# Layer-0 experts in 36 tiles of 128 slots in place of 48 tiles of 96, with one chain of scatters

**Trace summary.** The page is one execution under the profiler, slowest core; times in us unless marked ns, Lnnn a source line. Parts: engine busy times, 40 slices in busy tenths (PEclk is TensorE's granted clock), DMA queues, the critical chain, the costliest instruction groups (busy, mean ns, idle before and its releaser), DMA issues.

```text
span 577.3 us, 11050 instructions
## 1 busy us (share of the span) xinstructions
PE 475.2 (82%) x3602; PEld 398.4 (69%) x3602; DVE 379.4 (66%) x1179; ACT 227.9 (39%) x492; POOL 309.7 (54%) x379
## 2 busy tenths in 40 slices
PE   5999999998787658556563447899999999999993
PEld 2766677767667457445453135899999999999883
DVE  2668999969844313112217677798989888897653
ACT  1146544413202211111211034566767666666341
POOL 5378765633127777777777455354546444434321
PEclk9899998959569968667877598999999999999998
DMA  6225961101135966566644433000000000000000
GB/s 207 80 83 181 313 202 41 41 19 44 41 107 163 242 153 168 128 148 158 147 68 43 93 114 111 1 2 19 1 20 3 20 12 9 20 1 20 1 18 20
DMA packets 34663, 47.13 MB, mean 82 GB/s; under 512 B 6741, under 2 KB 28466, under 8 KB 34610
## 3 DMA queue, kind: packets, MB, share of 16 engines
q1 hardware_dynamic: 25650, 35.59, 19.5%
q0 software_dynamic: 7680, 10.33, 10.5%
q10 hardware_dynamic: 1280, 0.55, 0.3%
HBM read 32.52 MB, written 13.92 MB: 80 GB/s over the span
## 4 chain that ended last, share of the span: by engine, by line
PE 40%; DMA 17%; issue 7%; DVE 4%; POOL 3%; ACT 1%; SPq 1%; POOLq 0%; DVEq 0%; ACTq 0%
PE bank L98 8%; PE bank L100 7%; PE bank L99 7%; DMA sum_scratch<-y_b,give 6%; DMA sum_scratch<-y_a,give 5%; DMA sum_scratch<-x_all,give 3%; PE bank L1297 3%; DMA late<-sum_scratch 2%; PE bank L1262 2%; PE bank L1313 2%; PE bank L1212 2%; PE bank L1305 1%; PE bank L1276 1%; DVE delta L1933 1%; PE bank L1112 1%
## 5 line engine op out<-in xcount | busy, mean ns | idle before, releaser
L631 POOL TENSOR_TENSOR act_low<-act,act_high 128x256 fp32r<-128x256 f32 x64 | 47.0, 737 | 85.7 <-ACT act_high L881 85.6
L98 PE MATMUL bank<-hT,gu_all_cut 128*128 128x256 f32 x256 | 74.0, 289 | 0.1
L99 PE MATMUL bank<-hT_low,gu_all_cut 128*128 128x256 f32 x256 | 71.8, 280 | 0.0
L1933 DVE SCALAR_TENSOR_TENSOR delta<-bank,share_c,delta 128x256 f32<-128x256 f32 x112 | 48.7, 476 | 21.0 <-PE bank L100 21.0
L100 PE MATMUL bank<-hT,late_cut 128*128 128x256 f32 x192 | 53.6, 279 | 0.0
L621 POOL TENSOR_TENSOR prob<-prob,rden 128x512 f32<-128x512 f32 x32 | 33.4, 1044 | 33.4 <-DVE rden L1847 29.4
L98 PEld LDWEIGHTS bank<-hT,gu_all_cut 128*128 128x128 f32 x256 | 48.1, 188 | 1.5 <-issue 1.3
L99 PEld LDWEIGHTS bank<-hT_low,gu_all_cut 128*128 128x128 f32 x256 | 48.2, 188 | 0.0
L876 ACT ACTIVATE silu<-bank 128x256 f32<-128x256 f32 x64 | 24.6, 384 | 51.0 <-PE bank L100 50.7
L98 PE MATMUL bank<-down_all_cut,act_high 128*128 128x256 f32 x128 | 40.0, 312 | 5.3 <-DVE delta L1933 5.3
L1212 PE MATMUL bank<-xbT,late 128*96 128x96 f32 x256 | 35.9, 325 | 7.6 <-DVE xbT L1761 6.9
(11 more groups left out here) (243 smaller groups left out, 1384.9 us busy)
## 6 DMA issues: line engine op xcount, KB each, us to landing
late<-in_gu SPq DMA_DIRECT2D x8, 768.0 KB, 5.2
late<-in_down SPq DMA_DIRECT2D x8, 384.0 KB, 5.1
x_all<-in_gu SPq DMA_DIRECT2D x4, 768.0 KB, 5.1
sum_scratch<-zrow SPq DMA_DIRECT2D x18, 128.0 KB, 1.9
x_all<-in_x SPq DMA_DIRECT2D x8, 256.0 KB, 2.9
sum_scratch<-x_all SPq DMA_DIRECT2D x8, 256.0 KB, 2.2
rows_scratch<-h_rows SPq DMA_DIRECT2D x8, 256.0 KB, 2.2
gu_all<-in_gu SPq DMA_DIRECT2D x8, 256.0 KB, 5.8
```

The source lines that it names most:

```text
L98: pe.matmul(out, left[0].bitcast(F32R), right[0].bitcast(F32R), start=start, stop=False)
L99: pe.matmul(out, left[0].bitcast(F32R), right[1].bitcast(F32R), start=False, stop=False)
L631: pool.tensor_tensor(act1_low[e % 2][:].bitcast(F32R), act1[e % 2][:], act1_high[e % 2][:], ALU.subtract)\
L1933: ins = dve.scalar_tensor_tensor(o_rows[:, j, :], banks[7][:, D * j:D * j + D], share_c[:, j, e:e + 1], before, ALU.mult, ALU.add)
```

**Old kernel.**

| what | value |
|---|---|
| median of 3 runs | 581.94 us |
| the profiled execution, its span | 579.25 us, 577.3 us |
| busy share PE, DVE, ACT, POOL | 82%, 66%, 39%, 54% |
| GpSimd scatter, `sum_scratch<-y_a` / `y_b` / `x_all` | 16 each, median 4.4 / 3.5 / 3.4 us from issue to landing |
| GpSimd gather, `xb_a` / `xb_b` | 16 each, median 2.9 / 3.0 us from issue to landing |
| weight loads of the experts, `late<-in_gu`, 768 KB | 8, median 5.2 us to landing |
| first and last scatter issued | 183.78 us, 321.42 us |
| first read of the sums by layer 1 issued | 325.1 us |

**Task.**

```python
pos = jnp.sum(jnp.cumsum(oh, axis=0) * oh, axis=-1) - 1      # place in the expert
valid = pos < CAP                                            # CAP = 96
xb = jnp.zeros((E, CAP + 1, H), x.dtype).at[flat_e, pos_c].set(x[tok])
gu = jnp.einsum('ech,eoh->eco', xb[:, :CAP], gate_up_proj)   # H = 256, 2 * 96 outputs
g, u = jnp.split(gu, 2, axis=-1)
out = jnp.einsum('eci,ehi->ech', silu(g) * u, down_proj)
y = out[flat_e, jnp.minimum(pos_c, CAP - 1)]
final = jnp.zeros_like(x).at[tok].add(y * w[:, None])        # weighted sum by token
```

**Modification.** The 4 x 96 = 384 slots of a group are cut into 3 tiles of 128 rows in place of 4 of 96, so gathers, transposes, weighting and scatters go by 36 tiles. The matmuls of gate and up stay by expert; those of down are cut into 8 parts a group in place of 4. A tile holds rows of two experts, so the two sums are the two halves of one tensor, for even and odd experts, and a row's index chooses the half. All 36 scatters stand in one chain: each waits for the landing of the one before it. GpSimd alternates one scatter and one gather. Loops are written out. The tables of the routing are 128 slots by 36 tiles in place of 96 by 48, and the 18 clears of the sums are 3 larger ones.

```diff
-            def add(i, h, experts):
-                q = TURN * i + h
-                hold(pool, S["give_set"], q + 1)
-                for e in experts:
-                    c, n = e // 2, e % 2
-                    hold(pool, S["yv_set" if e < 2 else "ya_set"], 2 * q + n + 1)
-                    hold(pool, S[f"scatter{c}"], 16 * ((EPG // 2) * q + n))
-                    pool.indirect_dma_start(sums_d[c], bass.IndirectOffsetOnAxis(ap=give[h][:, e:e + 1], axis=0),
-                                            y[h][:, e, :], None, compute_op=ALU.add).then_inc(S[f"scatter{c}"], 16)
+            def add(q, n):
+                h, tile = q % TURN, TPG * q + n
+                c = 0
+                at_least(pool, S["give_set"], q + 1)
+                if n < 2:
+                    at_least(pool, S["yv_set"], 2 * q + n + 1)
+                else:
+                    at_least(pool, S["ya_set"], q + 1)
+                at_least(pool, S["scatter0"], 16 * tile)
+                pool.indirect_dma_start(sums_d[c], bass.IndirectOffsetOnAxis(ap=give[h][:, n:n + 1], axis=0),
+                                        y[h][:, n, :], None, compute_op=ALU.add).then_inc(S[f"scatter{c}"], 16)
...
-            def experts(i, h, last=False):
-                for part in ((0, 2), (1, 3)):
-                    add(i, h, part)
-                    if not last:
-                        fetch(i + 1, h, part)
...
+            for q in range(QG):
+                for n in range(TPG):
+                    add(q, n)
+                    if q + TURN < QG:
+                        fetch(q + TURN, n)
...
-                for e in range(EPG):
-                    if e % 2 == 0:
-                        at_least(pe, S["act0_set"], 2 * q + e // 2 + 1)
-                        at_least(pe, S["ya_set" if e else "yv_set"], 2 * q)
-                    mm = pe.matmul(banks[4 + e // 2][0:CAP, D * (e % 2):D * (e % 2) + D], act0[:, e, :],
-                                   down0[h][:, e, :], start=True, stop=True)
+                for n, parts in enumerate(TILE_PARTS):
+                    at_least(pe, S["act0_set"], 2 * q + (1 if n == 0 else 2))
...
+                    for row, e, first, count in parts:
+                        mm = pe.matmul(banks[4 + n // 2][row:row + count, D * (n % 2):D * (n % 2) + D],
+                                       act0[:, e, first:first + count], down0[h][:, e, :], start=True, stop=True)
```

More of the change, by code:

```diff
@@ L24 @@
 QG = NEW // EPG
+TPG = EPG * CAP // P
+NT = QG * TPG
 TURN = 3
@@ L34 @@
 DEPTH0 = 9
+TILE_PARTS = (((0, 0, 0, 64), (64, 0, 64, 32), (96, 1, 0, 32)), ((0, 1, 32, 64), (64, 2, 0, 64)),
+              ((0, 2, 64, 32), (32, 3, 0, 32), (64, 3, 32, 64)))
 SCORE0_BANK = (2, 0, 5, 3)
@@ L59, in constants @@
     c[:, C_HEAD8:C_HEAD8 + 8] = p[:, None] // DH == np.arange(8)
-    c[:, C_SLOTE:C_SLOTE + EPG * EPG] = np.eye(EPG).reshape(-1)
+    for n in range(TPG):
+        c[:, C_SLOTE + EPG * n:C_SLOTE + EPG * n + EPG] = ((P * n + p) // CAP)[:, None] == np.arange(EPG)
+        c[:, C_SLOTE + EPG * TPG + n] = PADROWS * ((P * n + p) // CAP % 2)
     c[:, C_PAD] = TOKENS + P + p
@@ L64, in constants @@
     c[:, C_E8:C_E8 + E1] = np.arange(E1)
-    c[:, C_NKEY:C_NKEY + NEW] = -KEYS * np.arange(NEW)
+    c[:, C_NKEY:C_NKEY + NEW] = -CAP * np.arange(NEW)
     c[:, C_TILE:C_TILE + BATCH * ST] = 1 + np.arange(BATCH * ST)
@@ L142, in build @@
         rows_d = nc.dram_tensor("rows_scratch", (PADROWS, ROW), F32, kind="Internal").ap()
-        sums_d = [nc.dram_tensor(f"sum{k}_scratch", (PADROWS, D), F32, kind="Internal").ap() for k in range(2)]
+        sums_d = [nc.dram_tensor(f"sum{k}_scratch", (2 * PADROWS, D), F32, kind="Internal").ap() for k in range(1)]
         out_v = out.rearrange("(b j p) d -> b p j d", j=ST, p=P)
@@ L146, in build @@
         rows_v = rows_d[0:TOKENS, :].rearrange("(b j p) d -> b p j d", j=ST, p=P)
-        sums_v = [s[0:TOKENS, :].rearrange("(b j p) d -> b p j d", j=ST, p=P) for s in sums_d]
+        sums_v = [s[n:n + TOKENS, :].rearrange("(b j p) d -> b p j d", j=ST, p=P) for s in sums_d for n in (0, PADROWS)]
         x_all = sb("x_all", [P, BATCH * ST, D])
@@ L223, in build @@
         low_b, high_b = (sb(n, [P, ST, TOPK], BF16) for n in ("low_b", "high_b"))
[L224 to L227, removed]
+        slot_low = sb("slot_low", [P, NT])
+        empty, second = (sb(n, [P, NT]) for n in ("empty", "second"))
+        slot_f = sb("slot_f", [P, NT])
+        slot_i, slot_g = (sb(n, [P, NT], U32) for n in ("slot_i", "slot_g"))
         zrow = sb("zrow", [P, ROW])
-        take = [sb(f"take{h}", [CAP, EPG], U32) for h in range(TURN)]
-        give = [sb(f"give{h}", [CAP, EPG], U32) for h in range(TURN)]
+        take = [sb(f"take{h}", [P, TPG], U32) for h in range(TURN)]
+        give = [sb(f"give{h}", [P, TPG], U32) for h in range(TURN)]
         NG, ND, NX = KC * EPG * 2 * INTER0, EPG * D, EPG * ROW
@@ L238, in build @@
         y_b = sb("y_b", [P, ND])
-        hot_low = y_b[:].bitcast(BF16)[:, 0:ST * CAP * TOPK].rearrange("p (j c k) -> p j c k", j=ST, c=CAP)
+        hot_low = y_b[:].bitcast(BF16)[:, 0:ST * P * TOPK].rearrange("p (j c k) -> p j c k", j=ST, c=P)
         hots = xb_a[:].bitcast(BF16)
-        hot_high = hots[:, 0:ST * NEW * TOPK].rearrange("p (j e k) -> p j e k", j=ST, e=NEW)
-        hot_value = hots[:, ST * NEW * TOPK:3 * ST * NEW * TOPK].rearrange("p (j v e k) -> p j v e k", j=ST, v=2, e=NEW)
+        hot_high = hots[:, 0:ST * NT * TOPK].rearrange("p (j e k) -> p j e k", j=ST, e=NT)
+        hot_value = hots[:, ST * NT * TOPK:3 * ST * NT * TOPK].rearrange("p (j v e k) -> p j v e k", j=ST, v=2, e=NT)
         gu0 = [v.rearrange("p (k e o) -> p k e o", k=KC, e=EPG)
@@ L247, in build @@
                  for v in (late[:, 2 * NG:2 * NG + ND], late[:, 2 * NG + ND:2 * (NG + ND)], x_flat[:, NG:NG + ND])]
-        y = [v[0:CAP].rearrange("p (e d) -> p e d", e=EPG)
+        y = [v[:, 0:TPG * D].rearrange("p (n d) -> p n d", n=TPG)
              for v in (y_a[:], y_b[:], x_flat[:, NG + ND:NG + 2 * ND])]
[L250 to L254, removed]
+        xb = [v[:, 0:TPG * ROW].rearrange("p (n r) -> p n r", n=TPG)
+              for v in (xb_a[:], xb_b[:], prob[:].rearrange("p j k s -> p (j k s)"))]
+        wpick = sb("wpick", [P, TPG, EPG])
+        wslot = [sb(f"wslot{h}", [P, TPG]) for h in range(TURN)]
         xbT = sb("xbT", [P, KC, EPG * CAP])
@@ L260, in build @@
         NE = KC * 2 * INTER1
-        x_add = late[:, 0:HALF * ST * D].rearrange("p (n d) -> p n d", d=D)
+        x_add = [v.rearrange("p (b j d) -> p b j d", j=ST, d=D) for v in
+                 (late[:, 0:HALF * ST * D], early[:, 1024:1024 + HALF * ST * D])]
+        x_add3 = [v.rearrange("p (j d) -> p j d", d=D) for v in
+                  [early[:, 3072 + 512 * n:3584 + 512 * n] for n in range(2)]
+                  + [y_b[:, 512 * n:512 * n + 512] for n in range(2)]]
         gu1_low = [v.rearrange("p (k s i) -> p k s i", k=KC, s=2)
@@ L281, in build @@
         tables = k1_all[:].rearrange("p n m a c -> p (n m a c)").bitcast(BF16)
-        iota_low = tables[:, 0:CAP * TOPK].rearrange("p (c k) -> p c k", c=CAP)
-        iota_high = tables[:, CAP * TOPK:(CAP + NEW) * TOPK].rearrange("p (e k) -> p e k", e=NEW)
+        iota_low = tables[:, 0:P * TOPK].rearrange("p (c k) -> p c k", c=P)
+        iota_high = tables[:, P * TOPK:(P + NT) * TOPK].rearrange("p (e k) -> p e k", e=NT)
         great = sb("great", [P, 4, 8])
@@ L342, in _ @@
             sp.dma_start(o2n_r[:], t["o2n"].partition_broadcast(P)).then_inc(S["route_in"], 16)
-            sp.dma_start(mask_u[:], t["mask1"]).then_inc(S["mask_u_in"], 16)
+            sp.dma_start(mask_u[:], t["mask1"]).then_inc(S["route_in"], 16)
             for g in range(4):
@@ L368, in _, with clear @@
             sp.dma_start(rows_d[TOKENS:PADROWS, :], zrow[:]).then_inc(S["zero_out"], 16)
[L369 to L372, removed]
+            def clear(k, row, n):
+                sp.dma_start(sums_d[k][row:row + P * n, :].rearrange("(n p) d -> p n d", p=P),
+                             zrow[:, None, 0:D].broadcast_to([P, n, D])).then_inc(S["zero_out"], 16)
+            for n in range(3):
+                clear(0, TOKENS + 6 * P * n, 6)
             store_x1(1)
@@ L418, in _ @@
                     load_w0(i, h)
-            sp.wait_ge(S["scatter0"], 16 * NEW // 2)
-            sp.wait_ge(S["scatter1"], 16 * NEW // 2)
+            sp.wait_ge(S["scatter0"], 16 * NT)
             sp.wait_ge(S["y_mm"], 2 * QG)
@@ L429, in load_x @@
                     hold(sp, S["x2_set"], b + 1)
-                sp.dma_start(x_add[:, bass.ds(ST * b, ST), :], sums_v[1][n]).then_inc(S["sum_in1"], 16)
+                sp.dma_start(x_add[0][:, b], sums_v[1][n]).then_inc(S["sum_in1"], 16)
                 hold(sp, S["sum_in0"], 16 * n + 16)
@@ L444, in _ @@
             for half in range(2):
-                with sp.Fori(0, HALF) as b:
+                for b in range(HALF):
                     load_x(b, half)
@@ L459, in _ @@
```

(142 more changed lines are left out.)

**Effect.** Slower: a run takes 6.1% more time than it did.

The changed kernel takes 616.05 us (median of 4 runs, 615.03 to 619.77), against 581.21 us for the kernel before in the same set of runs (median of 4, 579.46 to 582.91). The ratio is 1.0611, interval 1.0555 to 1.0668: about 35 us slower.

The account below looks back on a forecast made before the run. The prediction took a single chain of scatter landings to bound the expert stage: 150 us plus rows 7 and longer landings 11, about 168 against 141 us. With 27 us more there and 2 to 4 less elsewhere: 606 us, range 588 to 622.

Parts of the forecast that it names:

- One chain of landings sets the stage: Expert stage: 24 steps on each of two sums become 36 in one chain, none shorter than landing and restart, 4.16 us.
- A floor of 36 x 4.16 = 150 us: Expert stage: 36 steps of landing and restart, 4.16 us each, take 150 us, already 9 us over the 141 before.
- Rows, 0.2 us for each scatter, 7 us in all: Scatters of the expert stage: rows rise from 96 to 128, estimated to add 0.2 us each, 7 us.
- Longer landings beside weight loads and gathers, 11 us: Expert stage: such landings, mostly hidden before, count in full in one chain, about 0.4 us for each of 27 steps.
- Elsewhere 2 to 4 us less: Outside the expert stage: 2 to 4 us less, with the first scatter perhaps starting 1 to 2 us sooner.
- The way to a faster kernel, a landing of 2.7 us with one scatter in flight: Expert stage: landing about 2.7 us, step 3.5 us, stage 126 us, kernel about 566 us; chance of faster 0.07.

**Why the direction and the cause were right and two terms mis-sized.**

The forecast was 606 us in a range of 588 to 622, slower with 0.88. The measured 616.05 us lie in the range, 10 us above the forecast. The kernel became slower because all 36 scatters wait for one another's landing in one chain, 4.65 us or more a step, which took the expert stage, from the first scatter to the last landing, from 141.0 to 177.8 us.

**One chain of landings sets the stage: right, and the main cause.** The forecast said that the stage from the first scatter to the last landing was paced by GpSimd's issuing (6.04 us for two scatters and two gathers), and that with a single chain it would be paced by landing plus restart. In the changed kernel GpSimd idles 1.8 us before each scatter until the one before it has landed, and the stage grew by 36.8 us, where the whole span grew by 36.1 us. With the 36 tiles divided over two chains again, the stage took 115.9 us and the kernel 550.95 us, 4.4% under the kernel before; layer 1 did not read the second tensor of sums in it, so a complete kernel would take longer. With the old 48 tiles of 96 rows in one chain, the stage took 223 us and the kernel 662.91 us, in one run. So what costs is the wait for the landing in one chain; fewer and larger tiles by themselves are a gain, but of issuing time, which the single chain no longer lets count.

**A floor of 36 x 4.16 = 150 us: right.** The old tiles in one chain had clean steps of 4.2 us, and so had the new ones when each scatter moved 96 rows: landing 3.35 us and 0.8 us to restart.

**Rows, 0.2 us for each scatter, 7 us in all: too small by half, the largest miss.** With all 128 rows a clean step is 4.65 us, with 96 of them 4.2 us: 0.45 us, or 16 us over 36 steps. The forecast's 0.2 us was an estimate without a row behind it. About 0.15 us of the 0.45 us is the making of descriptors (1.59 against 1.44 us); the rest falls between their end and the landing. The kernel as a whole gained only about 8 us with 96 rows, as its long steps were longer. The Trainium skill, in DMA: Bandwidth & Descriptors, section on the anatomy of a GpSimd DMA, gives a fixed part of about 2.0 us and bytes at 436 GB/s; an estimate from it for the 32 KB that each scatter grew is 0.08 us. The measured 0.45 us is far above that for these scatters with an add to rows in HBM, and the measurement decides.

**Longer landings beside weight loads and gathers, 11 us: right in size, partly by luck.** The excess of the long steps is 11.3 us. With the weights loaded in part only, it was 3.6 us, so the loads make 7.7 us of it. The forecast spread 0.4 us over 27 steps, but clean steps have none of it and a dozen long ones have it all. And 2.0 us of it is the step of 6.66 us at 335.03 us, beside no load and no gather, which the forecast did not have. Before the change, long landings existed too and were hidden in part only. The timeline of GpSimd in the kernel before has the round whose scatter took 6.61 us to land:

```profile
196.42 1.46 POOL L572 DMA_INDIRECT sum_scratch<-y_b,give  x1 [0.84 <-DMA sum_scratch<-y_a,give]
...
203.85 1.46 POOL L572 DMA_INDIRECT sum_scratch<-y_b,give  x1 [1.72 <-DMA sum_scratch<-y_b,give]
```

That round took 203.85 - 196.42 = 7.43 us in place of 6.04. The 18 rounds with gathers took 114.1 us, 5.4 us more than 18 x 6.04.

**Elsewhere 2 to 4 us less: too much.** The first scatter starts 2.5 us sooner, but the part after the last landing took 254.3 in place of 252.5 us, so 0.7 us are left. Part of the 1.8 us may be the first read of the second sum, 4.41 us where it took 2.88 us. But one execution of each kernel is compared here, and those of the changed kernel differ by more among themselves (spans of 613.1 to 617.7 us), so the cause stays open.

**The way to a faster kernel, a landing of 2.7 us with one scatter in flight: did not come.** With 96 rows and one scatter in flight a clean landing took 3.3 to 3.4 us, the same as with two chains before (3.35 us), so a second scatter in flight made no difference to it.

The sum by the measured terms: 36 x 4.16 = 150, rows 16, long steps 11, together 177 us against 177.8 measured, where the forecast had 168 us for the stage.

**What to carry to other kernels.**

When a chain of DMAs waits each for the landing of the last, price it as number x (landing + restart), here 36 x 4.65 = 167 us before the long steps, and compare that with the issuing time of the same work, here 3.2 us a tile; the larger one sets the stage. Before merging two such chains, ask what hides the landing then: fewer transfers helped only when two chains stood side by side, where the same 36 tiles took 115.9 us in place of 177.8. A landing that is off the path at first hides costs (rows, restart, most of the long landings beside loads) that come due together once it is on it.

**What the runs showed of the hardware that was not expected.**

A scatter of 96 rows lands about 3.35 us after its issue when it stands clear of loads and casts, whether or not a second scatter is in flight (3.35 us before the change, with two) and whether or not a gather is issued behind it (3.35 and 3.38 us with one in flight). 128 rows take 3.7 to 3.9 us. If every 32 rows cost 0.45 us, 96 rows would make 1.35 of the 3.35 us, an estimate; most of the wait is then not the rows, but a third more rows is not free either.

One long landing near the end belongs to no load: 5.90 us at 335.03 us in the changed kernel. GpSimd's timeline has it, with descriptors taking 3.72 us in place of 1.55:

```profile
330.26 1.92 POOL L581 DMA_INDIRECT sum_scratch<-y_b,give  x1 [3.01 <-DMA sum_scratch<-y_a,give]
335.03 3.72 POOL L581 DMA_INDIRECT sum_scratch<-y_b,give  x1 [2.86 <-DMA sum_scratch<-y_b,give]
341.69 1.55 POOL L581 DMA_INDIRECT sum_scratch<-y_b,give  x1 [2.94 <-DMA sum_scratch<-y_b,give]
```

VectorE's timeline in the same stretch:

```profile
335.75 1.42 DVE L1945 TENSOR_TENSOR xb_b_cut<-down_all,xb_b_cut 128x256 fp32r<-128x256 f32 x4
337.21 2.13 DVE L1949 CAST gu_all_cut<-gu_all 128x512 fp32r<-128x512 f32 x6
339.26 1.69 DVE L1949 CAST down_all_cut<-down_all 128x256 fp32r<-128x256 f32 x8
```

The landing ends at 340.93 us and the casts at 340.95 us. With light weight loads the same casts ran from 329.42 to 333.17 us and the scatter issued at 327.36 us landed at 333.19 us. With two chains the casts ended at 295.22 us and a scatter that took 6.32 us landed at 295.17 us. In both one-chain kernels with 96 rows a scatter under way when the casts began took 5.6 to 5.7 us and landed 0.5 us before they ended. So five times a scatter that met the start of these casts landed some 2 us late, near their end. In the kernel before, a scatter issued in the midst of them, at 321.42 us with casts from 319.19 to 323.13 us, had descriptors of 1.44 us and landed after 3.35 us, not late at all. The Trainium skill, in SBUF — State Buffer, section on the two separate sides, tells of a trap in which VectorE copies of fp32 within the SBUF lock GpSimd out of a shared port, so that it can't write descriptors. The five late landings agree with that in time, the punctual one does not support it, and no run took the casts away, so the mechanism stays open here.
